# Attention output normalised with features on partitions, and projected one step later, in a vision tower on one core

**Trace summary.** How to read it: one execution, slowest core, us unless ns; L and a number is a source line. 1 busy time by engine, 2 the same in 40 slices (tenths; PEclk the granted TensorE clock), 3 DMA queues, 4 the chain that set the end, 5 groups by cost and what they waited for, 6 DMA issues and landing times.

```text
span 2124.3 us, 49570 instructions
## 1 busy us (share of the span) xinstructions
PE 1967.7 (93%) x17072; PEld 1771.2 (83%) x17072; DVE 1422.9 (67%) x4599; ACT 775.4 (37%) x1921; POOL 595.7 (28%) x1550
## 2 busy tenths in 40 slices
PE   6399994899999999999999999999999999999997
PEld 6399993688888888888888888888888888888886
DVE  7011112588877878787878787877787878788873
ACT  0000001344444444444444444444444444444442
POOL 2000001233333333333333232323333333333331
PEclk9699996799999999999999999999999999999998
DMA  6255531111111111111111111111111111111100
GB/s 253 85 192 186 183 102 48 39 48 48 49 49 45 47 43 50 40 49 44 49 40 50 44 47 48 47 48 47 48 47 48 47 47 49 45 48 48 47 24 10
DMA packets 135109, 134.28 MB, mean 63 GB/s; under 512 B 18433, under 2 KB 129793, under 8 KB 130689
## 3 DMA queue, kind: packets, MB, share of 16 engines
q1 hardware_dynamic: 121250, 121.61, 19.5%
q10 hardware_dynamic: 13632, 9.64, 1.5%
HBM read 53.21 MB, written 19.27 MB: 34 GB/s over the span
## 4 chain that ended last, share of the span: by engine, by line
PE 78%; issue 3%; ACT 2%; DVE 1%; SPq 1%; POOL 0%; DMA 0%; POOLq 0%; DVEq 0%
PE X L599 15%; PE Y L615 10%; PE X L591 9%; PE W L591 9%; PE X L609 8%; PE Z L706 8%; PE X L605 5%; PE W L643 5%; PE W L583 5%; PE Z L716 2%; PE Y L609 2%; ACT ynT L841 1%; PE Z L780 1%; SPq L511 0%; SPq L515 0%
## 5 line engine op out<-in xcount | busy, mean ns | idle before, releaser
L534 POOL TENSOR_TENSOR rstd<-vare,mhalf 98x2 f32<-98x2 f32 x128 | 88.3, 690 | 1093.8 <-DVE vare L984 1093.8
L855 ACT ACTIVATE probs<-Y 98x490 f32<-98x490 f32 (+1 forms) x512 | 247.1, 536 | 201.1 <-PE Y L615 201.1
L1006 DVE TENSOR_REDUCE mx<-X 98x4 f32<-98x784 f32 x192 | 186.6, 972 | 130.1 <-PE X L609 127.4
L543 POOL TENSOR_TENSOR hold<-mhalf 98x1 f32<-98x1 f32 x640 | 143.7, 224 | 390.1 <-ACT probs L855 346.4
L545 POOL TENSOR_SCALAR_AFFINE_SELECT probs<-probs 98x294 f32<-98x294 f32 x512 | 228.3, 446 | 0.0
L706 PE MATMUL Z<-probs,vaug 98*32 98x196 f32 (+1 forms) x3072 | 183.4, 295 | 3.2 <-POOL probs L545 3.2
L599 PE MATMUL X<-xnT,w 97*96 97x196 f32 (+1 forms) x1024 | 185.1, 333 | 0.0
L605 PE MATMUL X<-maskn,ident 98*98 98x196 bf16 (+3 forms) x768 | 127.3, 275 | 54.6 <-issue 30.1
L309 PE MATMUL Y<-weff,xts 128*96 128x192 f32 x768 | 132.2, 334 | 48.5 <-DMA xts<-xt 33.4
L599 PEld LDWEIGHTS X<-xnT,w 97*96 97x96 f32 (+1 forms) x1024 | 169.6, 166 | 5.3
L309 PEld LDWEIGHTS Y<-weff,xts 128*96 128x96 f32 x768 | 128.3, 168 | 49.8 <-issue 48.8
(11 more groups left out here) (127 smaller groups left out, 3878.8 us busy)
## 6 DMA issues: line engine op xcount, KB each, us to landing
xts<-xt SPq DMA_DIRECT2D x32, 1152.0 KB, 5.4
qstack<-qparts SPq DMA_DIRECT2D x384, 73.5 KB, 2.6
kstack<-kparts SPq DMA_DIRECT2D x384, 73.5 KB, 2.6
ha<-h_tokens SPq DMA_DIRECT2D x64, 147.0 KB
out<-res SPq DMA_DIRECT2D x64, 147.0 KB
h_tokens<-hos ACTq DMA_DIRECT2D x128, 72.0 KB
wraw<-wtok SPq DMA_DIRECT2D x5, 576.0 KB, 6.0
w<-t SPq DMA_DIRECT2D x1, 1336.8 KB
```

Source lines behind the costliest of these rows:

```text
L543: nc.gpsimd.tensor_tensor(hold[:, n:n + 1], mhalf[:, 0:1], mhalf[:, 1:2], ALU.subtract)
L855: nc.scalar.activation(probs[:, g, bank, 0:USED[bank]], Y[0:TB, bank, 0:USED[bank]], ACT.Exp).then_inc(sem["cexp"], 1)
L1006: nc.vector.tensor_reduce(mx[:, 1, 4 * g:4 * g + 4].rearrange("p (a b) -> p a b", a=2), X[0:TB, 0:2, 0:2 * T].rearrange("p a (h j) -> p a ...
```

**Timings so far.**

- time, median of 3 runs: 2143.66 us (2137.91 to 2144.86)
- span of the profiled execution: 2124.3 us
- TensorE matmul busy: 1967.7 us (93%)
- TensorE weight load busy (overlaps): 1771.2 us (83%)
- VectorE busy: 1422.9 us (67%)
- ScalarE busy: 775.4 us (37%)
- GpSimd busy: 595.7 us (28%)
- chain that ended last: TensorE 78%, issue 3%, ScalarE 2%, VectorE 1%

**Computes.**

```python
h = tokens(x) @ W + b
# attention
qkv = layernorm(h) @ w_attn + b_attn          # q scaled by 16 ** -0.5
scores = q @ k.T + q @ rel.T                  # per head, causal
probs = softmax(scores)
y = (probs @ v).transpose(0, 2, 1, 3).reshape(b, t, c)
h = h + y @ w_proj + b_proj
# feed-forward: 3 experts of 64 features, each a causal attention, gated by the top two
h = h + ffn(layernorm(h))
```

**Modification.** After the values, ScalarE copies them from PSUM to yT as before. Now the sync engine's DMA packs the numerators from yT into ynum (96 feature rows, two halves) and the sums into rd (48 rows of 49). At the head of the next step VectorE takes the reciprocal of rd; DMA writes it to DRAM and reads it back spread over the 16 features of each head (yrec); GpSimd multiplies into ynT. The projection then runs in the next step, in stage DE, after the second group of b; the weights' rows are put into the new order of features on the host. y1, y2 and recombine are gone. The places of d1, f3, the residual, the two norms and of pieces of ScalarE and GpSimd in the step are changed as well, and bank W's order with them.

```diff
...
           ("c4", C, "cexp", 8), ("b4", B, "mT_ready", 1)],
-    "Z": [("e2", F, "fmT_ready", 1), ("p", C, "y_read", 2), ("y1", C, "yn_ready", 1)],
-    "W": [("a1", A, "xnT_ready", 1), ("d1", DE, "xn2T_ready", 1), ("f2", F, "comb_ready", 1),
-          ("f3", F, "combT_ready", 1), ("f4", F, "res_ready", 1),
-          ("y2", C, "ynT_ready", 1), ("cp", C, "h2_ready", 1)],
+    "Z": [("e2", F, "fmT_ready", 1), ("p", C, "y_read", 2)],
+    "W": [("a1", A, "xnT_ready", 1), ("cp", DE, "h2_ready", 1), ("f2", F, "comb_ready", 1),
+          ("d1", DE, "xn2T_ready", 1), ("f3", F, "combT_ready", 1), ("f4", F, "res_ready", 1)],
 }
...
     s_ps=3, maxn=6, m_parts=1, mT_ps=1, mT_ready=1,
-    st_ps=4, cexp=8, cmasked=8, pv_done=4, y_ps=1, y_read=2, ynat_ps=1, yn_ready=1, ynT_ps=1, ynT_ready=1, proj_ps=1,
+    st_ps=4, cexp=8, cmasked=8, pv_done=4, y_read=2, rr_ready=1, ynT_ready=1, proj_ps=1,
     h2_ready=1, xn2_ready=1, xn2T_ps=1, xn2T_ready=1, f_ps=1, fq_ready=1, fk_ready=1,
...
-OWN = dict(norm=4, norm2=4, max=3, fmax=3, comb=2, conv=3, gate=3, gate2=9, yn=1, top=2)
+OWN = dict(norm=4, norm2=4, max=3, fmax=3, comb=2, conv=3, gate=3, gate2=9, top=2)
...
+        rr_dram = nc.dram_tensor("rr_rows", (4, 3 * T), F32, kind="Internal").ap()
         h_dram = nc.dram_tensor("h_tokens", (IMAGES, GRID, GRID, D), F32, kind="Internal").ap()
...
         stack_in = [semaphore(f"stack_in{k}") for k in range(QUAD)]
+        y_in = semaphore("y_in")
+        rr_out = semaphore("rr_out")
+        rr_in = semaphore("rr_in")
         mrow_in = [semaphore(f"mrow_in{k}") for k in range(QUAD)]
...
         yT = sb("yT", [128, 3, T])
-        rden = sb("rden", [TB, 2, HEADS])
-        yn = sb("yn", [TB, 2, D])
+        ynum = sb("ynum", [DH, 2, T])
+        yrec = sb("yrec", [DH, 2, T])
+        rd = sb("rd", [HEADS * 4, T // 4])
+        rr = sb("rr", [HEADS * 4, T // 4])
         fq01 = sb("fq01", [128, 2, T])
...
                 for st in steps(sp):
+                    if st.active(DE):
+                        wait_ready(sp, st, "rr_ready", DE)
+                        sp.dma_start(rr_dram, rr[:, :]).then_inc(rr_out, 16)
+                        sp.wait_ge(rr_out, st.image(DE) * 16 + 16)
+                        for a in range(4):
+                            to = slice(a % 2 * 3 * HD, (a % 2 + 1) * 3 * HD)
+                            sp.dma_start(yrec[to, a // 2, :], rr_dram[a:a + 1].to_broadcast([HD, 3 * T])
+                                         ).then_inc(rr_in, 16)
                     if st.active(NEXT):
...
                                          ).then_inc(stack_in[k], 16)
+                    if st.active(C):
+                        wait_ready(sp, st, "ynT_ready", C, back=1)
+                        wait_ready(sp, st, "y_read", C)
+                        for a in range(4):
+                            to = slice(a % 2 * 3 * HD, (a % 2 + 1) * 3 * HD)
+                            sp.dma_start(ynum[to, a // 2, :], yT[32 * a:32 * a + HD, :, :]).then_inc(y_in, 16)
+                        sp.dma_start(rd[:, :], yT[HD:128:32, :, :]).then_inc(y_in, 16)
                     if st.active(F):
...
+                def normalise(st):
+                    pool.wait_ge(rr_in, st.image(DE) * 64 + 64)
+                    pool.wait_ge(y_in, st.image(DE) * 80 + 80)
+                    wait_ready(pool, st, "proj_ps", DE, back=1)
+                    nc.gpsimd.tensor_tensor(ynT[0:DH, :, :], ynum[:, :, :], yrec[:, :, :], ALU.mult
+                                            ).then_inc(sem["ynT_ready"], 1)
...
                 for st in steps(pool):
+                    if st.active(F):
+                        causal(st, F, fprobs, "fexp", "fmasked")
+                    if st.active(DE):
+                        normalise(st)
+                    if st.active(C):
+                        causal(st, C, probs[:, 0], "cexp", "cmasked", 0)
                     if st.active(DE):
                         deviation(st, DE, vare2, rstd2, "var2_ready", "rstd2_ready")
-                    if st.active(F):
-                        causal(st, F, fprobs, "fexp", "fmasked")
                     if st.active(C):
-                        causal(st, C, probs[:, 0], "cexp", "cmasked", 0)
                         causal(st, C, probs[:, 1], "cexp", "cmasked", 2)
...
-                def y1(st):
-                    wait_ready(pe, st, "y_read", C)
-                    for b in range(2):
-                        for g in range(3):
-                            mm = nc.tensor.transpose(Z[0:TB, b, g * 128:(g + 1) * 128],
-                                                     yT[:, g, b * TB:(b + 1) * TB], ident)
-                    mm.then_inc(sem["ynat_ps"], 1)
-                def y2(st):
-                    st.wait_bank(pe, sem, "W", "y2")
-                    wait_ready(pe, st, "yn_ready", C)
-                    turned(W, yn).then_inc(sem["ynT_ps"], 1)
...
                     st.wait_bank(pe, sem, "W", "cp")
-                    wait_ready(pe, st, "ynT_ready", C)
+                    wait_ready(pe, st, "ynT_ready", DE)
                     natural(W, ynT, wproj, D).then_inc(sem["proj_ps"], 1)
...
                         c_group(st, 0)
-                    if full[DE]:
-                        d1(st)
                     if full[B]:
                         b_group(st, 1)
+                    if full[DE]:
+                        cp(st)
                     if full[C]:
...
                         p_group(st, 1)
+                    if full[DE]:
+                        d1(st)
+                    if full[C]:
                         c_group(st, 3)
-                    if full[F]:
-                        f3(st)
-                    if full[C]:
                         p_group(st, 2)
...
                         d2(st)
+                    if full[F]:
+                        f3(st)
                     if full[C]:
...
                         b4(st)
-                    if full[C]:
-                        y1(st)
                     if full[DE]:
                         e1(st)
-                    if full[C]:
-                        y2(st)
-                    if full[DE]:
                         e1_rest(st)
-                    if full[C]:
-                        cp(st)
...
-                    wait_ready(act, st, "ynat_ps", C, back=1)
+                    n = st.image(C + 1)
+                    if not isinstance(n, int) or n >= 0:
+                        act.wait_ge(y_in, n * 80 + 80)
                     copy(yT[:, 0:2, :].rearrange("p g t -> p (g t)"), Z[:, 0, 0:2 * T]).then_inc(sem["y_read"], 1)
...
                         exp_c(st, 0)
-                    if full[DE]:
-                        turned_in(st, DE, "xn2T_ps", "xn2T_ready", xn2T)
                     if full[A]:
...
                         a_mids(st)
+                    if full[DE]:
+                        turned_in(st, DE, "xn2T_ps", "xn2T_ready", xn2T)
                     if full[C]:
                         exp_c(st, 3)
+                    if full[DE]:
+                        project_f(st)
                     if full[F]:
                         turned_in(st, F, "combT_ps", "combT_ready", combT)
-                    if full[DE]:
-                        project_f(st)
                     if full[C]:
...
                         max_rows(st)
-                    if full[C]:
-                        turned_in(st, C, "ynT_ps", "ynT_ready", ynT)
                     if full[DE]:
...
-                def recombine(st):
-                    o = own["yn"]
-                    o.begin(st.image(C))
-                    wait_ready(dve, st, "ynat_ps", C)
-                    sums = Z[0:TB, :, 0:2 * D].rearrange("p b (h d) -> p b h d", h=HEADS)
-                    o.mark(nc.vector.reciprocal(rden[:, :, :], sums[:, :, :, HD]))
-                    o.wait()
-                    wait_ready(dve, st, "ynT_ps", C, back=1)
-                    nc.vector.tensor_tensor(
-                        yn[:, :, :].rearrange("p b (h d) -> p b h d", h=HEADS), sums[:, :, :, 0:HD],
-                        rden[:, :, :].unsqueeze(3).to_broadcast([TB, 2, HEADS, HD]), ALU.mult
-                    ).then_inc(sem["yn_ready"], 1)
+                def denominators(st):
+                    dve.wait_ge(y_in, st.image(DE) * 80 + 80)
+                    nc.vector.reciprocal(rr[:, :], rd[:, :]).then_inc(sem["rr_ready"], 1)
...
                 def residual_first(st):
-                    k = st.slot(C, QUAD)
-                    wait_ready(dve, st, "proj_ps", C)
+                    k = st.slot(DE, QUAD)
+                    wait_ready(dve, st, "proj_ps", DE)
                     nc.vector.tensor_tensor(both(h2[:, k]), W[0:TB, 0:2 * D], both(ha[:, k]), ALU.add
...
                     full = {stage: st.active(stage) for stage in (NEXT, A, B, C, DE, F)}
+                    if full[DE]:
+                        denominators(st)
                     if full[B]:
                         max_b(st, 0)
```

(23 more changed lines are left out.)

**Outcome.** The kernel now needs 17.6% more time.

The kernel got slower: 2511.36 us (2506.17 to 2521.26) against 2140.78 us, a ratio of 1.176 with a 95% interval of 1.170 to 1.182. That is 371 us, or 5.8 us for each of the 64 steps. Forecast were 2200 us and at most 2265 us: the direction was right, the size was not.

A forecast was written before the change was run, and what follows sets the result against it. TensorE was taken to set the pace: a 27.3 us step, less 1.4 of work, plus 2.4 of waiting, made 28.3; with overlap 0.9 us more a step, about 57 us in all, giving 2200 us, range 2095 to 2265.

The forecast's parts named there:

- 27.3 - 1.4 + 2.4 us a step: Step of one image: 27.3 us before, less removed TensorE work, plus the wait for comb, giving 28.3 us.
- the second norm waits 2.4 us a step for the combine: At the second norm's transposes on TensorE: VectorE's chain to comb outlasts TensorE's 4.7 us of work; about 2.4 us a step.
- The chain on VectorE: VectorE after the projection: residual, statistics, norm, maximum, rest of the keys, gate and combine take 7.1 us in all.
- 1.4 us a step of TensorE's work comes off: On TensorE: ten transposes (0.82 and 0.50 us) and the short wait before the projection go, some 1.4 us a step.
- the sync queue by itself holds a step of 27 to 28 us: Sync queue: five more copies behind the twelve, ahead of VectorE's reciprocal; this path alone holds a step of 27 to 28 us.
- some of the loss overlaps the fetch of the loop: At the loop's fetch: some of the 28.3 us sum overlaps it, so 0.9 us more a step is taken, about 57 us.

**Why the forecast had the direction and missed the size.**

The forecast was 57 us more, the measurement 371 us. The direction was right for the reason given, a new wait in front of the second norm's transposes. The step that failed is the sum, 27.3 - 1.4 + 2.4 us a step: it counted 1.4 us of removed TensorE work as won, put new waits for bank X at nothing, and priced the wait for VectorE at its own length, with nothing for the slower clock behind it. What was shown in its place: with eight of the ten removed transposes taken out of the kernel before, alone, only 0.24 us a step came off; new waits for bank X took 2.3 us a step; and the mean granted clock was 0.91 against 0.99, which is worth about 2.7 us a step.

The main cause of the loss, and the largest part that a run takes back, is the wait of TensorE in front of the second norm's transposes, for VectorE's combine of the feed-forward experts, which the change put behind a chain that begins with the projection: 59.6 us in 1000 us, 2.0 us a step, and a half clock after it. With two pieces of VectorE's work, the rest of the keys and the end of the gate, moved ahead of the residual, and nothing else changed, the kernel took 2365.3 us instead of 2511.4. With the ten new DMAs left out as well it took 2280.6 us. Set against the kernel before as timed beside each (2140.8, 2134.9 and 2148.4 us), the loss was 371 us, then 230, then 132: 140 us went with the move, and 98 us more with the DMAs, which counted only once the wait was gone. The last 132 us were not divided further by a run; in that last kernel TensorE still waits 3.3 us a step, for the old stack copies (1.0), for ScalarE's copies out of bank X (0.7), for the residual (0.7), for the maxima of the feed-forward scores (0.6) and for the sum of the keys (0.3), where it waited 0.7 us in all before.

- That the second norm waits 2.4 us a step for the combine: right. The chain on VectorE was put at 7.1 us and took 6.9; TensorE waited 2.0 us a step for the combine and 0.3 for the residual.

- That 1.4 us a step of TensorE's work comes off: wrong, and this term was sized by the wrong thing. It was the length of the transposes with the short wait before the projection, read from their rows. Most of this was time that TensorE would have had to wait anyway, for bank X to be read out. With eight of the ten taken out of the kernel before, and everything else left, 15 us came off where that rule gives 64, and a new wait of 0.6 us a step for ScalarE's copies out of bank X appeared. The sign was in the trace before: ScalarE's copies out of bank X ended 0.1 us ahead of the matmuls that the transposes preceded. In the changed kernel this time shows as two new waits, 0.7 us a step for the copies and 1.4 us for the maxima, the second at the place where the projection had stood. The projection was moved and not removed, so that wait is a price of the move, and the sum put it at nothing. Stand-ins of 1.5 us a step put back at these two places, in the kernel with the gate ahead, removed both waits and cost 19 to 32 us, a fifth to a third of their length.

- A term was missing: the clock. After an idle time of 1.9 us in front of the second norm's transposes the granted clock read 0.50, the lower of the two levels, 1.2 of 2.4 GHz, for about 6 us behind it, though TensorE was busy in all of them, and the twelve matmuls of the second norm's projection took 4.3 us instead of 2.3. Two steps with the same matmuls took 33.1 us with the fall and 29.8 us without it. The mean granted clock from 1000 to 2000 us was 0.91, against 0.99 before. With twelve useless transposes put into the wait the same matmuls went back from 500 to 346 ns and the kernel took 2421.1 us: 90 us less with more work. The Trainium skill, on the page "TensorE: Matmul & The Clock Gate", section "What's actually happening", says that a clock gate lets the array have either half or all of 2.4 GHz, set by how busy it has been; the rows at 0.50 and 1.00 agree. No such term was in the sum, and the rule that a wait costs its own length was therefore too low for this one.

- That the sync queue by itself holds a step of 27 to 28 us: not shown by any run, since the step was 33 us by other waits, and leaving out all ten DMAs took only 15 us off (one execution). It became a path of its own only with the wait for the combine gone: then VectorE stood 2.0 us at a time in front of the reciprocal, for the sums to land, and leaving the DMAs out took off 85 to 98 us.

- That some of the loss overlaps the fetch of the loop: possible, and small. The stop at the turn of the loop, for which the profile shows no releaser, was 0.5 us a step before and 0.3 after.

The sum of a step, from rows: 27.0 before; less 1.3 of work (0.82 and 0.50); 2.3 more for the combine and the residual; 2.3 for bank X (maxima, copies, keys' sum); less 0.5 for the loop's turn and for the short wait before the projection, which is gone; and the clock, by an estimate that takes time at half clock as half lost, (1 - 0.91) x 33.3 = 3.0 against (1 - 0.99) x 27.0 = 0.3, so 2.7 more. That makes 32.5 us. The count of whole images gave 33.3, the run times give 32.8 (27.0 and 371/64); what is left is less than the count of images can tell. The waits do not add up as gains: the wait and its half clock are more than 4 us of that sum, and taking the wait away gave 140/64 = 2.2 us a step. Most of the clock came back (0.96), but waits for the DMA, the residual and the loop's turn came out behind.

**What to carry to other kernels.**

Before work is taken off a busy in-order engine, look at what else ends within a few tenths of a microsecond of the work's end: where another engine's readout of a bank is just done in time, the work was filler, and its removal buys a wait. When a piece is moved to another place in the order, follow the chain behind it to the engine that must answer, and put that engine's independent work ahead of the chain and not behind it. A wait on TensorE should be priced with the slower clock that may follow it.

**What the runs showed of the hardware that was not expected.**

In the changed kernel an idle time of 1.9 us in front of the second norm's transposes, in a step in which TensorE was busy for 28.6 of 33.1 us, was followed in most steps by a granted clock of 0.50 for about 6 us (in 22 of 28 steps looked at, the projection's twelve matmuls behind it took 3.8 to 4.3 us instead of 2.3), and in others, with an equal idle time, by no fall at all (0.90 and 1.00 over two steps in a row with the same matmuls); the traces don't say what decides. The sync queue was held as long by a copy of 36.8 KB within SBUF as by one of 73.5 KB: in the step from 1466 us on, 2.53 us for four of the first and 3.79 us for six of the second, 0.63 us each (3.06 us for the four in the step shown above).
